# A graph network on one core: the fixed operands of the one-hot compares in PSUM, and one product bank in the edge stage

**Profile.** How to read it: one execution, slowest core, us unless ns; L and a number is a source line. 1 busy time by engine, 2 the same in 40 slices (tenths; PEclk the granted TensorE clock), 3 DMA queues, 4 the chain that set the end, 5 groups by cost and what they waited for, 6 DMA issues and landing times. The chain is left out here.

```text
span 13432.6 us, 182915 instructions
## 1 busy us (share of the span) xinstructions
PE 8026.2 (60%) x42379; PEld 7014.6 (52%) x42380; DVE 5838.6 (43%) x20704; ACT 1981.8 (15%) x5191; POOL 8850.7 (66%) x9107
## 2 busy tenths in 40 slices
PE   4388888886333333533333366666665677777768
PEld 3276666664333333433333355555553577777767
DVE  3365655566222222322222253333335455555544
ACT  0011111111000000000000011111110244444443
POOL 0077777772777777477777737777770477777761
PEclk9955555556555555555555555555555677777778
DMA  0222222220111111111111112222221222222243
GB/s 8 31 57 55 56 55 55 56 56 17 26 26 26 26 26 26 25 26 26 26 26 26 26 38 50 50 50 50 50 48 33 56 53 53 52 52 52 53 46 25
DMA packets 832526, 534.85 MB, mean 40 GB/s; under 512 B 512698, under 2 KB 654312, under 8 KB 830827
## 3 DMA queue, kind: packets, MB, share of 16 engines
q0 software_dynamic: 279040, 233.47, 11.4%
q1 hardware_dynamic: 552954, 295.63, 8.3%
HBM read 439.75 MB, written 88.35 MB: 39 GB/s over the span
## 5 line engine op out<-in xcount | busy, mean ns | idle before, releaser
L1926 POOL DMA_INDIRECT att_got<-rows,att_idx x2064 | 1963.2, 951 | 595.8 <-issue 542.8
L936 POOL DMA_INDIRECT src_table<-l_row_window,l_at x1664 | 1894.5, 1139 | 548.5 <-issue 467.2
L1257 POOL DMA_INDIRECT l_got<-rows,l_window x1664 | 1673.8, 1006 | 503.8 <-issue 503.0
L1257 POOL DMA_INDIRECT l1a_ring<-rows,l1a_window x1664 | 1617.6, 972 | 503.9 <-issue 502.1
L1257 POOL DMA_INDIRECT l1b_ring<-rows,l1b_window x1664 | 1616.9, 972 | 503.8 <-issue 502.4
L1303 PE MATMUL l1a_total<-l1a_ring,l1a_onehot 128*128 x3520 | 807.4, 421 | 1389.8 <-DMA l1a_ring<-rows,l1a_window 1386.1
L1303 PE MATMUL l1b_total<-l1b_ring,l1b_onehot 128*128 x3520 | 807.4, 421 | 1379.5 <-DMA l1b_ring<-rows,l1b_window 1375.7
L1303 PEld LDWEIGHTS l1a_total<-l1a_ring,l1a_onehot 128*128 128x128 f32 x3520 | 767.2, 330 | 1430.0 <-issue 1430.0
L1303 PEld LDWEIGHTS l1b_total<-l1b_ring,l1b_onehot 128*128 128x128 f32 x3520 | 767.2, 330 | 1419.7 <-issue 1419.7
L1957 PE MATMUL att_flipped<-ident,att_got 128*97 128x128 f32 x2064 | 442.5, 351 | 693.1 <-DMA att_got<-rows,att_idx 604.6
L1332 DVE TENSOR_TENSOR l1a_onehot<-dst_local,iota_row 128x1024 f32<-128x1024 f32 x220 | 269.5, 1225 | 1310.4 <-PE l1a_total L1303 1309.8
(11 more groups left out here) (380 smaller groups left out, 14321.9 us busy)
## 6 DMA issues: line engine op xcount, KB each, us to landing
att_Tt<-T SPq DMA_DIRECT2D x2064, 32.5 KB
ea<-l_made SPq DMA_DIRECT2D x208, 256.0 KB
l_attr<-ea SPq DMA_DIRECT2D x208, 256.0 KB
l_ring<-in_edge_attr_dram SPq DMA_DIRECT2D x207, 256.0 KB
att_got<-rows,att_idx POOLq DMA_INDIRECT x2064
src_table<-l_row_window,l_at POOLq DMA_INDIRECT x1664
l1a_ring<-rows,l1a_window POOLq DMA_INDIRECT x1664, 2.5
l1b_ring<-rows,l1b_window POOLq DMA_INDIRECT x1664, 2.5
```

What stands on the lines that cost most here:

```text
L936: pool.indirect_dma_start(src_table, bass.IndirectOffsetOnAxis(ap=at[r % 2][:, t:t + 1], axis=0), row_window[r // HALF][:, r % HALF * J + ...
L1257: pool.indirect_dma_start(to(r)[:, t, 0:D], None, rows, bass.IndirectOffsetOnAxis(ap=at, axis=0)).then_inc(arrived[r % GB], 16)
L1926: pool.indirect_dma_start(got[k][:, t, 0:D], None, rows, bass.IndirectOffsetOnAxis(ap=idx[k][:, t:t + 1], axis=0)).then_inc(gathered[k], 16)
```

**Starting point.**

| | before |
|---|---|
| median of 3 runs | 13383.0 us (13378.33 to 13402.91) |
| profiled execution | 13434.66 us, span 13432.6 us |
| POOL (GpSimd) busy | 8850.7 us (66%) |
| PE (TensorE) busy | 8026.2 us (60%) |
| DVE (VectorE) busy | 5838.6 us (43%) |
| indirect scatters of the edge stage | 1894.5 us in 1664 |
| indirect gathers of l1a, l1b, l2 | 1617.6, 1616.9 and 1673.8 us in 1664 each |
| POOL over 40 slices | 0077777772777777477777737777770477777761 |
| PEclk over 40 slices | 9955555556555555555555555555555677777778 |

**Task.**

```python
# layer 0 (edge stage): sum of edge attributes at the target node
agg = segment_sum(edge_attr, dst, N)
# layer 1 (count stages l1a, l1b): mean of the neighbours' rows, twice
summed = segment_sum(h[src], dst, N);  cnt = segment_sum(ones, dst, N)
# layer 2 (edge stage, then message stage l2)
ea  = silu(edge_attr @ We + be)
msg = silu(maximum(x[src] + ea, 0.0) @ Wm + bm)
agg = segment_sum(msg, dst, N)
# layer 3: attention of each source over its targets, with a softmax by segment
...
x = layernorm(x + layer(x))   # after each layer
```

**Change tried.** In each of the four stages DVE copies the fixed row 0..127 into a PSUM bank at the start, and the compares read it there and no longer in SBUF. In the edge stage the column `line_ids` is copied too. The compare with `line_ids` was a `tensor_scalar` of bf16 values by a column in SBUF. It becomes a `tensor_tensor` with the column broadcast from PSUM, in float32. The two small compares of `hots` read float32 from PSUM where they read bf16 from SBUF. To free a bank, the edge stage's `product` has one buffer and not two, so TensorE's `multiply` waits for the `Silu` of the group just before.

```diff
 edges_and_ranks
-        product = ps("product", [P, J, D])
+        product = ps1("product", [P, J, D])
+        iota = ps1("iota", [P, P + 1])
...
                 def multiply(v, r, turn):
-                    wait(pe, made_ready, v - 1)
-                    to = product[r % 2][:].rearrange("p t f -> p (t f)")
+                    wait(pe, made_ready, v)
+                    to = product[:].rearrange("p t f -> p (t f)")
...
                 dve.memset(s["acc"][:], 0.0).then_inc(started, 1)
+                dve.tensor_copy(iota[:, 0:P], s["iota_row"][:]).then_inc(started, 1)
+                dve.tensor_copy(iota[:, P:], s["line_ids"][:]).then_inc(started, 1)
...
                     dve.tensor_tensor(hot_hi[r % 4][:], s["src_hi"][:, cols].unsqueeze(2).broadcast_to([P, J, HI]),
-                                      s["iota_b"][:, 0:HI].unsqueeze(1).broadcast_to([P, J, HI]), ALU.is_equal)
+                                      iota[:, 0:HI].unsqueeze(1).broadcast_to([P, J, HI]), ALU.is_equal)
                     dve.tensor_tensor(hot_lo[r % 4][:], s["src_lo"][:, cols].unsqueeze(2).broadcast_to([P, J, LO]),
-                                      s["iota_b"][:, 0:LO].unsqueeze(1).broadcast_to([P, J, LO]), ALU.is_equal)
+                                      iota[:, 0:LO].unsqueeze(1).broadcast_to([P, J, LO]), ALU.is_equal)
...
-                    dve.tensor_scalar(hot_line[r % 4][:].rearrange("h j p -> h (j p)"), line[r % 2][:], s["line_ids"][0:HL, :], None, ALU.is_equal).then_inc(hots_ready, 1)
+                    dve.tensor_tensor(hot_line[r % 4][:].rearrange("h j p -> h (j p)"), line[r % 2][:], iota[0:HL, P:].broadcast_to([HL, J * P]), ALU.is_equal).then_inc(hots_ready, 1)
...
 compare, in edges_and_ranks and in gather_sum
                     dve.tensor_tensor(onehot[r % 2][:], s["dst_local"][:, bass.ds(v * J, J)].unsqueeze(2).broadcast_to([P, J, P]),
-                                      s["iota_row"][:].unsqueeze(1).broadcast_to([P, J, P]), ALU.is_equal).then_inc(onehot_ready, 1)
+                                      iota[:, 0:P].unsqueeze(1).broadcast_to([P, J, P]), ALU.is_equal).then_inc(onehot_ready, 1)
...
 scalar engine of edges_and_ranks
-                    act.activation(made[r % 2][:], product[r % 2][:], ACT.Silu).then_inc(made_ready, 1)
+                    act.activation(made[r % 2][:], product[:], ACT.Silu).then_inc(made_ready, 1)
...
 gather_sum
+        iota = ctx.enter_context(nc.psum_tensor(f"{name}_iota", [P, P], F32))
...
+                dve.tensor_copy(iota[:], s["iota_row"][:]).then_inc(started, 1)
```

More of the change, by code:

```diff
@@ L872, in edges_and_ranks @@
         started = s["gather_started"]
-        s["gathers_begun"] = STARTED = s.get("gathers_begun", 0) + 1
+        s["gathers_begun"] = STARTED = s.get("gathers_begun", 0) + 3
         line = pair("line", [HL, J * P], BF16)
@@ L1215, in gather_sum @@
         started = s["gather_started"]
-        STARTED = s.get("gathers_begun", 0) + 1 + (kind == "count")
+        STARTED = s.get("gathers_begun", 0) + 2 + (kind == "count")
         s["gathers_begun"] = STARTED
@@ L1332, in compare @@
                     dve.tensor_tensor(onehot[r % 2][:], s["dst_local"][:, bass.ds(v * J, J)].unsqueeze(2).broadcast_to([P, J, P]),
-                                      s["iota_row"][:].unsqueeze(1).broadcast_to([P, J, P]), ALU.is_equal).then_inc(onehot_ready, 1)
+                                      iota[:].unsqueeze(1).broadcast_to([P, J, P]), ALU.is_equal).then_inc(onehot_ready, 1)
                 def add(v, r, turn):
```

**Predicted.** GpSimd (POOL) was taken to bound the edge, count and message stages. Gains of 270 us (edge), 50 us in each count stage and 50 us (message) sum to 420 us, less 20 to 30 us: 12990 us, range 12900 to 13130 us.

**After the run.** Faster: a run takes 2.9% less time than it did.

| | before | after |
|---|---|---|
| median | 13391.49 us (4 runs) | 12997.74 us (4 runs) |
| ratio | | 0.9706, 95% interval 0.9694 to 0.9718 |
| profiled execution | 13434.66 us, span 13432.6 us | 13036.86 us, span 13035.0 us |
| edge stage, first to last issue | 2423.5 us | 2125.0 us |
| count stages l1a, l1b | 2126.1, 2125.5 us | 2080.1, 2080.1 us |

The kernel is 394 us faster. The four stages give 434.9 us: 298.5 + 46.0 + 45.4 + 45.0. The rest of the profiled span is 37 us longer: the last stage, behind attention, is 38 us longer, attention 21 us shorter, and the remaining stretches together 20 us longer. No line of the last stage or of attention was changed.

The account below looks back on a forecast made before the run.

Parts of the forecast that it names:

- GpSimd's issues bound the four stages, as they idle only 0.30 us between two: Edge, count and message stages: GpSimd sets the pace, idling between two indirect DMAs only the 0.30 us every issue shows.
- The excess over an undisturbed issue is the hold, and the PSUM operand ends it: Issues of 0.96 us take 2.52 us at DVE's two-SBUF-operand compares; the change takes most such operations away.
- The held issue ends 0.9 us after the compare's end: An issue of 2.52 us meeting DVE's compares was said to end 0.9 us after the compare has ended.
- Edge stage, 270 us: Edge stage: excess of 0.18 us an issue, 1.45 us per group of 8, 300 us over 208 groups; 270 us counted.
- the 0.2 us a group (about 40 us) set aside for `split`: Edge stage: `split`, a short two-operand operation that stays, was put at up to 0.2 us a group.
- An issue that meets the run of compares is held until the run is over: Edge stage: an issue meeting DVE's run of compares takes 2.52 us and ends only after the compare has ended.
- TensorE is next, at 10.2 us a group: Edge stage: TensorE allows no period under about 10.2 us, against 11.7 us before and 10.3 us for GpSimd's new one.
- Count stages, 50 us each: Each count stage: (972 - 942) ns x 1664 gives 50 us, with 942 ns the estimated undisturbed gather.
- Message stage, 50 us, as `join` still reads two SBUF operands: Message stage: excess of 106 us by the same estimate, of which 50 us is counted since `join` keeps two SBUF operands.
- The longer compare with the ids, 0.7 us a group, fits into idle time; the single product bank costs nothing: Edge stage: the slower `line_ids` compare fits DVE's idle time; the product bank is free long before the next multiply.
- 20 to 30 us held back: Deduction of 20 to 30 us from the summed gain of 420 us, as TensorE and GpSimd are then nearly level.

**Why the prediction was right.**

**Main cause.** In the kernel before, the issue of an indirect DMA on GpSimd waits, inside the instruction, while DVE runs a compare whose two operands are both in SBUF. GpSimd's issues one after the other set the pace of all four stages, so each hold is lost time. With nothing changed in the new kernel but the tile of the fixed row and the ids moved from PSUM back to SBUF, it took 13370 us, 0.9957 of the kernel before, where the new kernel has 0.9706. In the count stages, where only the one-hot compare differs, one issue is 945 ns with the row in PSUM and 976 ns with the same row in SBUF. In the edge stage a part of the hold can begin ahead of the compare (below). The rows of a count stage before show the hold: the issue that starts during the compare takes 1.24 us, the one that started ahead of it 0.94 us.

```profile
5008.93 0.94 POOL L1257 DMA_INDIRECT l1a_ring<-rows,l1a_window  x1 [0.30 <-issue]
5009.38 1.23 DVE L1332 TENSOR_TENSOR l1a_onehot<-dst_local,iota_row 128x1024 f32<-128x1024 f32 x1 [6.36 <-PE l1a_total L1303]
5010.18 1.24 POOL L1257 DMA_INDIRECT l1a_ring<-rows,l1a_window  x1 [0.30 <-issue]
```

The Trainium skill, "SBUF — State Buffer", section "Who interferes with whom", says that a DVE instruction with two SBUF inputs contends with a GpSimd instruction that reads SBUF, and one with at most one SBUF input outside the two-port modes does not. The 976 and 945 ns agree. The section also infers that a `tensor_tensor` doesn't stall the generation of descriptors. There the measurement decides: issues of indirect DMAs were held for 0.3 us in the count stages and for up to 1.6 us in the edge stage by such compares.

**Point by point.**

- *GpSimd's issues bound the four stages, as they idle only 0.30 us between two.* Right. From first to last issue the stages gave 298.5, 46.0, 45.4 and 45.0 us, and the issue time in them fell by 299.1, 45.9, 45.3 and 44.8 us: one for one.
- *The excess over an undisturbed issue is the hold, and the PSUM operand ends it.* Right, in size too. The undisturbed issue was put at 960 ns in the edge stage and 942 ns in the others, and the means after are 959 and 945 ns. Of the edge stage's 1664 issues before, 215 are held, and they hold the whole excess of 300 us.
- *The held issue ends 0.9 us after the compare's end.* Nearly: it ends at 2013.55, 0.90 us after DVE's next operation starts (2012.65) and 0.83 us after the compare's recorded end (2012.72).
- *Edge stage, 270 us.* 298.5 us. The mis-sized term is the 0.2 us a group (about 40 us) set aside for `split`, the short operation between the compares, which keeps two SBUF operands. It does hold an issue, but only one that starts 0.07 to 0.16 us into it, and by 0.1 us at most. In the kernel after 11 of the 1664 issues start there, so it cost under 1 us in all:

```profile
1515.28 0.29 DVE L1084 SCALAR_TENSOR_TENSOR l_parts<-l_base,l_parts 25x144 f16<-25x144 f32 x1
1515.36 1.05 POOL L937 DMA_INDIRECT src_table<-l_row_window,l_at  x1 [0.30 <-issue]
```

- *An issue that meets the run of compares is held until the run is over.* True of the kernel before, but no rule; it didn't enter the sum. With the row back in SBUF and the longer compare with the ids the run is 0.7 us longer, and the edge stage was faster than before: 1081 ns an issue against 1139, as the issue was let through when `split` started. What counts is which issue is caught, and by what. The new form of the ranking compares, with all operands in SBUF, saved 96 us of issue time, and 101 us with their operands in PSUM and the one-hot compare left in SBUF. The one-hot compare's operand moved alone saved 269 of 299 us.
- *TensorE is next, at 10.2 us a group.* The period is 2125.0 / 208 = 10.2 us, with TensorE busy for 96% of it. The 10.2 us were read as a floor from one wait of 1.52 us in one period, and that is a little too high: TensorE's busy time is 2034 / 208 = 9.8 us a group. The two being nearly level cost nothing: the issues still idle only their 0.33 us on average.
- *Count stages, 50 us each.* 46.0 and 45.4 us, the 942 ns having been 3 ns too low.
- *Message stage, 50 us, as `join` still reads two SBUF operands.* 45.0 us, but by luck. `join`, the operation that adds the edge attributes to the gathered rows, still catches issues in the kernel after:

```profile
7707.77 0.69 DVE L1333 TENSOR_TENSOR l_got<-l_got,l_attr 128x512 f32<-128x512 f32 x1 [5.97 <-DMA l_got<-rows,l_window]
7707.85 1.42 POOL L1261 DMA_INDIRECT l_got<-rows,l_window  x1 [0.30 <-issue]
```

  In this stage before, 161 issues of over 1.0 us met the compare alone and 45 met `join`, with 81 and 22 us above 945 ns an issue; after, 124 met `join`, with 57 us. So most of the excess was the compare's, and `join` took a part of the gain back. In two other kernels with the same code in this stage (the one-hot compare alone on PSUM, and the ranking compares back in SBUF) the mean issue was 956 and 955 ns and not 979, up to 39 us less, as `join` met only 33 and 40 issues of over 1.0 us. What shifts `join` against the issues from one kernel to the next isn't shown. A group that isn't caught, with the one-hot compare alone on PSUM, has the issue start just ahead of `join`:

```profile
8708.34 0.95 POOL L1261 DMA_INDIRECT l_got<-rows,l_window  x1 [0.30 <-issue]
8708.35 0.72 DVE L1333 TENSOR_TENSOR l_got<-l_got,l_attr 128x512 f32<-128x512 f32 x1 [5.48 <-DMA l_got<-rows,l_window]
```

- *The longer compare with the ids, 0.7 us a group, fits into idle time; the single product bank costs nothing.* Both right. The compare went from 477 to 1205 ns. DVE's wait for the scatters before `l_at` shrank from 673.5 us in the stage to 187.1 us, and the idle time in front of issues that ended with `l_at` didn't grow (80.4 and 71.6 us). The Trainium skill, "VectorE: DVE Perf Modes", "Why PSUM operands drop a tier", says that a PSUM operand shuts out the mode that needs both SBUF ports. No run here shows that: in its new form the compare took 1.21 us with its fixed operand in SBUF too, so here the change from `tensor_scalar` to `tensor_tensor` cost the time and not the place. With the single product bank alone in the kernel before, the ratio was 1.0002 (0.9993 to 1.0012).
- *20 to 30 us held back.* They were held back for TensorE and GpSimd being level, which cost nothing. The sum in the four stages came out at 434.9 us and not 420. The profiled span kept 397.6 us of it. So it is luck that the forecast of 12990 us lies 8 us from the measured 12997.74: the stages gave 15 us more than the sum, and other stretches took 37 us back, which nothing in the prediction foresaw. The largest part lies in the last stage, behind attention's last issue, where no line was changed: 212.8 us before, 250.6 us after. The windows of that stage, before and after:

```profile
13220.00:13432.00 212.00, 193.09 (x1688) 191.01 (x1688) 118.21 (x237) 74.57 (x148) 0.70 (x1) 0.93 0.09 18
```

```profile
12784.00:13035.00 251.00, 219.94 (x1736) 218.27 (x1736) 121.43 (x250) 77.70 (x156) 1.01 (x2) 0.83 0.11 17
```

  TensorE's granted clock was 0.93 of full speed (2.4 GHz) there before and 0.83 after. In all profiled executions the stage's length goes with that clock: 212.8 to 215.5 us at 0.93 and 0.94 (four kernels), 227.0 us at 0.89, and 235.3 to 250.6 us at 0.83 (three kernels). One of the last three, with 235.6 us, is the kernel with the one-hot compare ahead of `split`, which is slower than the kernel before, so the lower clock doesn't come with the gain alone. The other three executions of the kernel after were 33 to 47 us shorter than the profiled one. Whether the change has a part in it isn't settled.

**Still open.** How early a two-operand compare starts to hold GpSimd. With the one-hot compare directly behind a PSUM-reading one, an issue that started 0.94 us ahead of it was held for 2.0 us, until it ended. With `split` between the two, the issue was held for 0.9 us and let through when `split` started; in the kernel before, an issue that started 0.26 us ahead of `split` wasn't let through there. In the count stages, with DVE idle before the compare, an issue that had started 0.45 us earlier wasn't held at all.

**What to carry to other kernels.**

Where GpSimd issues indirect DMAs back to back, compare the mean duration of an issue with its minimum: in these stages the difference was time held up by DVE, although the page calls it busy. Moving the fixed operand of DVE's compare to PSUM removed the hold here, and it paid even though the edit gave up the fast form of one compare (0.48 to 1.20 us), as DVE had slack. The price of a hold isn't the length of DVE's operation but the issue it happens to catch, so two such edits don't add up, and the order of DVE's operations alone can move it: here from 1078 to 1200 ns an issue (the second in one execution).

**What the runs showed of the hardware that wasn't expected.**

- The hold can begin before the compare's recorded start when DVE is busy with another operation: an issue of 2.98 us with its start 0.94 us ahead of the compare.
- A held issue ends 0.90 to 0.93 us after DVE's next operation has started, in every row shown of the edge stage. An undisturbed one takes 0.96 us, so nearly all of it is still to be done by then.
- A wait is seen the other way too. In the kernel after, the small `tensor_scalar` on `place` (128 x 8) takes 246 ns in the mean where it took 173. The 110 of 208 that began 0.5 to 0.7 us into an issue took 0.31 us in the mean and ended about 0.03 us ahead of the issue's end; the 43 that began in its first 0.5 us took 0.17 us. One of the 110:

```profile
2001.89 0.96 POOL L937 DMA_INDIRECT src_table<-l_row_window,l_at  x1 [0.31 <-issue]
2002.30 0.17 DVE L1065 SCALAR_TENSOR_TENSOR l_place<-l_place_f,l_before_in_tile 128x8 int32<-128x8 f32 x1
2002.49 0.32 DVE L1067 TENSOR_SCALAR l_place<-l_place 128x8 int32<-128x8 int32 x1
```

  It ends at 2002.81, just ahead of the issue (2002.85), while the operation just before it, beside the same issue, kept its 0.17 us.
- `split`, a `scalar_tensor_tensor` with both operands in SBUF on 25 partitions, holds an issue too: one that started 0.08 us into `split` took 1.05 us, and those that started over 0.17 us into it took their 0.96 us.
